# Graph network kernel: accumulating gathers, one block for scans and final part, half chunks in the edge phase

## The diff under test

- Edge phase: the 16 gathers of a chunk signal in two halves. TensorE starts on the first eight and does the transposes, products and even-edge products of quarters 0 and 1 before it waits for the second half. ScalarE stages the next indices after both halves.
- The statistics of all but the last two chunks are aggregated ahead of the last two; the two aggregates are then combined by six small operations.
- z1 of the first seven node groups stays in SBUF; only the other seven go to DRAM and come back. The residual is written and read back in node-group order at the start of the edge phase. The bias b2b is added by groups in the final part and not at once at the start.
- The gathers of the sums add into the tile of the even rows (accumulating DMA), after that tile has been normalized, so the separate add of VectorE goes.
- The final part stands in the block of the scans, each engine going on right behind its last scan step.

```diff
...
-        z1_store = dram("z1_store", [P, NP])
+        z1_store = dram("z1_store", [P, NP // 2])
...
-        s_mrow = sems("s_mrow")
+        s_mrow = [sems("s_mrow_early"), sems("s_mrow_late")]
...
-        z1_part = [late[:, STAGING + (1 + b) * GP:STAGING + (2 + b) * GP] for b in range(2)]
-        assert STAGING + 3 * GP <= NP and NG - AHEAD < C // 2
+        z1_part = late[:, STAGING + GP:STAGING + 2 * GP]
+        KEPT = NG // 2
+        z1_kept = nodes[:, NC * D:NC * D + KEPT * GP]
+        assert STAGING + 2 * GP <= NP and NG - AHEAD < C // 2 and AHEAD < KEPT
...
+        def combined(share):
+
+            mean, var = norm[:, 0:1], norm[:, 1:2]
+            mean1, var1, mean2, var2, apart, tmp = [norm[:, k:k + 1] for k in range(6, 12)]
+            V(nc.vector.tensor_tensor(apart, mean1, mean2, ALU.subtract))
+            V(nc.vector.tensor_scalar(tmp, var2, 1.0 - share, None, ALU.mult))
+            V(nc.vector.scalar_tensor_tensor(mean, apart, share, mean2, ALU.mult, ALU.add))
+            V(nc.vector.scalar_tensor_tensor(tmp, var1, share, tmp, ALU.mult, ALU.add))
+            V(nc.vector.scalar_tensor_tensor(apart, apart, share * (1.0 - share), apart, ALU.mult, ALU.mult))
+            V(nc.vector.tensor_tensor(var, tmp, apart, ALU.add))
...
-                            gather(edge_in[b][:, j, 0:D], h1_table, b, j, s_mrow[b])
+                            gather(edge_in[b][:, j, 0:D], h1_table, b, j, s_mrow[2 * j // J][b])
...
-                    sp.dma_start(z1_store.rearrange("f (g n) -> g f n", n=GP)[g], z1_part[b]).then_inc(s_hzs[b], 16)
+                    sp.dma_start(z1_store.rearrange("f (g n) -> g f n", n=GP)[g - KEPT], z1_part).then_inc(s_hzs, 16)
...
-                sp.wait_ge(s_xb, 1)
                 sp.dma_start(x1_nodes.rearrange("(p i) d -> p i d", i=NC), x_sb).then_inc(s_byp, 16)
-                def turn(t, left=0):
+                for g in range(2, AHEAD + 1):
+                    load_h(g)
+                sp.wait_ge(s_byp, 48)
+                sp.dma_start(x_sb.rearrange("p (g r) d -> p g r d", r=G),
+                             x1_nodes.rearrange("(g p r) d -> p g r d", p=P, r=G)).then_inc(s_xr, 16)
...
-                        pe.wait_ge(s_mrow[b], t * (16 * J) + 16 * J)
+                        pe.wait_ge(s_mrow[0][b], t * (8 * J) + 8 * J)
...
                         product(0)
-                        transposes(2)
                         freed(pe, s_zrc[1 - b], turned(t, b, 1))
                         by_edge(0)
                         product(1)
+                        by_edge(1)
+                        pe.wait_ge(s_mrow[1][b], t * (8 * J) + 8 * J)
+                        transposes(2)
                         transposes(3)
-                        by_edge(1)
                         product(2)
                         by_edge(2)
...
                         copy_t(0)
-                        act.wait_ge(s_mrow[b], t * (16 * J) + 16 * J)
-                        stage(b, J, src_t[:, cols(t, b, J, 2)])
                         copy_t(1)
                         freed(act, s_zs[b], t * 16)
                         copy_z(0)
+                        copy_z(1)
+                        for half in range(2):
+                            act.wait_ge(s_mrow[half][b], t * (8 * J) + 8 * J)
+                        stage(b, J, src_t[:, cols(t, b, J, 2)])
                         copy_t(2)
-                        copy_z(1)
                         copy_t(3)
                         copy_z(2)
                         copy_z(3)
...
-                nc.vector.tensor_tensor(x_sb[:, :, :], x_sb[:, :, :],
-                                        b2b_rows[:, :].unsqueeze(1).broadcast_to([P, NC, D]), ALU.add).then_inc(s_xb, 1)
...
+                dve.wait_ge(s_zb[1], (C // 2 - 1) * Q)
+                V(nc.vector.bn_aggr(norm[:, 6:8], bn[:, 0:(C - 2) * Q * 6]))
                 for b in range(2):
                     first = (C - 2 + b) * Q
                     stats(C // 2 - 1, b, lambda q: slice((first + q) * 6, (first + q + 1) * 6))
                     if b == 0:
                         even_rows(C // 2 - 1, b)
                 dve.wait_ge(s_zb[1], C // 2 * Q)
-                norm_of(dve, s_sd1, bn, E, EP, vecs[:, 1:2], vecs[:, 2:3], s_bn1, True)
+                V(nc.vector.bn_aggr(norm[:, 8:10], bn[:, (C - 2) * Q * 6:C * Q * 6]))
+                combined((C - 2) / C)
+                norm_of(dve, s_sd1, None, E, EP, vecs[:, 1:2], vecs[:, 2:3], s_bn1, True)
...
-                nc.gpsimd.indirect_dma_start(got_sums[:, i, :], None, z_rows_d,
-                                             bass.IndirectOffsetOnAxis(ap=sum_i[:, i:i + 1], axis=0)
-                                             ).then_inc(s_nrow[max(0, g - (NG - 3))], 16)
+                nc.gpsimd.indirect_dma_start(even_rows_n[:, i, :], None, z_rows_d,
+                                             bass.IndirectOffsetOnAxis(ap=sum_i[:, i:i + 1], axis=0),
+                                             compute_op=ALU.add).then_inc(s_nrow[max(0, g - (NG - 3))], 16)
...
+                sp.wait_ge(s_add, C)
+                sp.dma_start(big[:, 0:(NG - KEPT) * GP], z1_store).then_inc(s_xr, 16)
...
-                for g in range(NG - 1):
+                for g in range(NG):
                     stored = nc.gpsimd.value_load(need_i[:, g:g + 1], min_val=3, max_val=C + 2)
-                    pool.wait_ge(s_zrs[1], 16 * (C // 2))
+                    pool.wait_ge(s_evens, g + 1)
                     pool.wait_ge(s_uc, stored)
                     sum_gathers(g)
...
+                def transposed(g):
+                    b = g % 2
+                    if g == 0:
+                        pe.wait_ge(s_nrow[0], 16 * G * (NG - 2))
+                    elif g >= NG - 2:
+                        pe.wait_ge(s_nrow[g - (NG - 3)], 16 * G)
+                    freed(pe, s_ntd, max(0, g - 1))
+                    for i in range(G):
+                        last = nc.tensor.transpose(banks[:, 2 * b * B + i * P:2 * b * B + (i + 1) * P],
+                                                   even_rows_n[:, g * G + i, :], ident[:, :])
+                    last.then_inc(s_nt, 1)
+
+                def multiplied(g):
+                    b = g % 2
+                    pe.wait_ge(s_ntd, g + 1)
+                    if g < 2:
+                        pe.wait_ge(s_uc, C - 1 + g)
+                    else:
+                        pe.wait_ge(s_nzc, g - 1)
+                    for k in range(2):
+                        last = nc.tensor.matmul(bank[4 + 2 * b + k][:, 0:H], w_sum[:, :], sums_t[b][:, k * H:(k + 1) * H],
+                                                start=True, stop=True)
+                    last.then_inc(s_nz, 1)
...
-        with nc.Block() as blk:
-            @blk.gpsimd
-            def _(pool):
-                sum_gathers(NG - 1)
...
-                def part_sums(t, b):
-                    here = cols(t, b, G)
-                    freed(dve, s_nt, group_before(t, b, 2))
-                    nc.vector.tensor_tensor(node_sums[b].rearrange("p (i d) -> p i d", d=HID), even_rows_n[:, here, :],
-                                            got_sums[:, here, :], ALU.add).then_inc(s_nsum, 1)
...
+                for g in range(NG):
+                    if g == KEPT:
+                        dve.wait_ge(s_xr, 32)
+                    dve.wait_ge(s_nz, g + 1)
+                    z1_halves = z1_of(g).rearrange("f (k n) -> f k n", k=2)
+                    nc.vector.tensor_tensor(z1_halves, product_banks(g % 2), z1_halves, ALU.add).then_inc(s_nzc, 1)
+                    dve.wait_ge(s_nzc, g + 1)
                     for k in range(2):
+                        last = nc.vector.bn_stats(bn2[:, (2 * g + k) * 6:(2 * g + k + 1) * 6], z1_halves[:, k, :])
                     last.then_inc(s_nzb, 1)
...
+                for g in range(NG):
+                    here = x_sb[:, g * G:(g + 1) * G, :]
+                    V(nc.vector.tensor_tensor(here, here, b2b_rows[:, :].unsqueeze(1).broadcast_to([P, G, D]), ALU.add))
+                    dve.wait_ge(s_no, g + 1)
+                    nc.vector.tensor_tensor(here, bank[6 + g % 2][:, 0:G * D].rearrange("p (i d) -> p i d", d=D),
+                                            here, ALU.add).then_inc(s_noc, 1)
...
```

More of the change, by code:

```diff
@@ L980, in build @@
         z_rows = [work[:, C * Q * 6 + b * CE // 2:C * Q * 6 + (b + 1) * CE // 2] for b in range(2)]
+        def combined(share):
[7 more added lines that the diff above has]
+            V(nc.vector.tensor_tensor(var, tmp, apart, ALU.add))
         def norm_of(dve, act_done, stats, real, padded, gamma, beta, done, positive):
             mean, var, m2, tmp, scale, shift = [norm[:, k:k + 1] for k in (0, 1, 2, 3, 4, 5)]
-            V(nc.vector.bn_aggr(norm[:, 0:2], stats))
+            if stats is not None:
+                V(nc.vector.bn_aggr(norm[:, 0:2], stats))
             V(nc.vector.tensor_scalar(mean, mean, padded / real, None, ALU.mult))
@@ L1051, in _, with turn @@
```

(135 more changed lines are left out.)

57 lines of the change are left out of this document (19 added, 38 removed).

## The program it belongs to

```python
h = jnp.maximum(_layernorm(x, axis=-1), 0.0)          # x: after the first (attention) layer
# edges
out = jnp.concatenate([h[src], edge_attr], axis=1)    # E x 128
out = out @ W1a + b1a
out = relu(batchnorm over all E rows (out, g1a, be1a))
out = out @ W2a + b2a
out = segment_sum(out, dst, num_segments=N)           # N x 128
# nodes
out = jnp.concatenate([h, out], axis=1) @ W1b + b1b
out = relu(batchnorm over all N rows (out, g1b, be1b))
x = x + out @ W2b + b2b
```

## Baseline

| what | us |
|---|---|
| median of 3 runs | 4785.51 (4783.43 to 4793.38) |
| the profiled execution | 4781.14 |
| its span in the trace | 4779.4 |
| last scan ends | 4656.19 |
| first step of the chain behind the load of z1 starts | 4681.52 |
| aggregate of the second batch norm starts | 4729.60 |
| start of the last add | 4776.14 |

### One profiled run, no edit

How to read it: one execution, slowest core, us unless ns; L and a number is a source line. 1 busy time by engine, 2 the same in 40 slices (tenths; PEclk the granted TensorE clock), 3 DMA queues, 4 the chain that set the end, 5 groups by cost and what they waited for, 6 DMA issues and landing times. The chain is left out here.

```text
span 4779.4 us, 51273 instructions
## 1 busy us (share of the span) xinstructions
PE 2696.3 (56%) x13018; PEld 1767.6 (37%) x13018; DVE 2268.7 (47%) x6967; ACT 1618.1 (34%) x3259; POOL 3282.9 (69%) x3445
## 2 busy tenths in 40 slices
PE   4444444444444444305778777777777777756666
PEld 3334434333443343302333333333333333333335
DVE  6666666666666666653222222222222222377884
ACT  4333222222222222322333333333333333366662
POOL 3777777777777777766777777777777777572240
PEclk7666666666666666656888888888888888855556
DMA  3222222222222222234555444444444444499983
GB/s 82 62 54 54 54 54 54 54 54 54 54 54 54 54 54 54 53 51 135 149 149 147 132 132 132 132 132 132 132 132 132 132 132 132 142 354 348 341 320 119
DMA packets 435139, 571.92 MB, mean 120 GB/s; under 512 B 309037, under 2 KB 313448, under 8 KB 409389
## 3 DMA queue, kind: packets, MB, share of 16 engines
q1 hardware_dynamic: 324988, 451.63, 29.3%
q0 software_dynamic: 109824, 120.01, 12.0%
q10 hardware_dynamic: 304, 0.03, 0.0%
HBM read 293.06 MB, written 278.35 MB: 120 GB/s over the span
## 5 line engine op out<-in xcount | busy, mean ns | idle before, releaser
L278 POOL DMA_INDIRECT work<-node_table,idx x1568 | 1485.2, 947 | 539.7 <-issue 465.6
L278 POOL DMA_INDIRECT big<-h_table,idx x1568 | 1483.1, 946 | 494.7 <-issue 472.3
L711 PE MATMUL banks<-tgt_n,big 128*128 128x98 f32 x3136 | 618.8, 389 | 901.5 <-ACT big L576 901.5
L1279 DVE BATCH_NORM_STATS2 work<-banks 128x512 f32 (+1 forms) x392 | 273.9, 699 | 1440.5 <-PE banks L1122 1440.5
L711 PEld LDWEIGHTS banks<-tgt_n,big 128*128 128x128 f32 x3136 | 602.5, 300 | 918.4 <-ACT big L576 918.4
L1210 ACT COPY big<-banks 128x512 f32<-128x512 f32 x392 | 405.0, 1033 | 794.3 <-PE banks L1126 792.4
L1113 PE MATMUL banks<-ident,big 128*128 128x128 f32 x1568 | 275.6, 318 | 455.5 <-DMA big<-h_table,idx 454.9
L660 DVE SCALAR_TENSOR_TENSOR work<-work,expo 128x65 f32<-128x65 f32 x1568 | 453.6, 289 | 74.9 <-ACT work L587 1.7
L582 ACT ACTIVATE expo<-expd 128x32 f32<-128x32 f32 x98 | 22.5, 229 | 1365.5 <-DVE expd L648 1365.5
L1122 PE MATMUL banks<-big,w1a 128*128 128x512 f32 x784 | 453.8, 663 | 18.1 <-ACT big L1205 18.1
L631 DVE CUSTOM_DVE_ANT_0 big<-banks,big 128x98 f32<-128x98 f32 x1568 | 289.0, 255 | 299.3 <-PE banks L711 299.2
(11 more groups left out here) (237 smaller groups left out, 3118.0 us busy)
## 6 DMA issues: line engine op xcount, KB each, us to landing
z_rows_d<-big SPq DMA_DIRECT2D x98, 1024.0 KB, 4.1
big<-z_rows_d SPq DMA_DIRECT2D x98, 1024.0 KB
att_sums<-work SPq DMA_DIRECT2D x98, 528.0 KB
even_table<-work SPq DMA_DIRECT2D x98, 512.0 KB, 5.8
z_rows_d<-work SPq DMA_DIRECT2D x98, 512.0 KB, 5.5
big<-in_edge_attr_dram SPq DMA_DIRECT2D x97, 512.0 KB
work<-node_table,idx POOLq DMA_INDIRECT x1568
big<-h_table,idx POOLq DMA_INDIRECT x1568
```

Source lines behind the costliest of these rows:

```text
L278: nc.gpsimd.indirect_dma_start(tile, None, table_, bass.IndirectOffsetOnAxis(ap=idx[b][:, i:i + 1], axis=0)).then_inc(signal, 16)
L711: last = nc.tensor.matmul(scores_of(j), hot_t[:, j * P:(j + 1) * P], tgt_n[:, :], start=True, stop=True)
L1279: nc.vector.bn_stats(bn[:, n(q)], bank[2 + q % 2][:, :]).then_inc(s_zb[b], 1)
```

## Expected

GpSimd's gather stream was taken to bound the edge phase and TensorE the final part's groups. Terms: 7 (edge phase) + 31 (behind the scans) - 3 (accumulating gathers) = 35 us gained, giving 4750 us, range 4728 to 4778.

## On the chip

The edit saved 1.0% of the run time.

| | before | after |
|---|---|---|
| median us | 4784.99 (4783.43 to 4793.38) | 4736.85 (4736.59 to 4737.73) |
| ratio to before, 95% interval | | 0.9899 (0.9888 to 0.9911) |
| profiled execution us / its span | 4781.14 / 4779.4 | 4736.6 / 4734.9 |

The account below looks back on a forecast made before the run.

Parts of the forecast that it names:

- Edge phase at the same pace: Edge phase: GpSimd's gather stream keeps its pace; starting TensorE after eight gathers takes about 7 us off what follows the last.
- Early aggregate worth nil: Path to the first batch norm: one long operation leaves, six small ones come, so the gain is nil.
- The final part: Behind the scans: TensorE sets the pace, 2.5 us a group at the high clock, about twice at the low; gain 31 us.
- Accumulating gathers take back 3 us: Sum gathers: adding into the tile makes them finish later, so 3 us are taken off the gain.
- The strongest way to a slower kernel: Scan phase, DMA share 0.97: accumulating gathers stretch it some 25 us, TensorE at low clock, near 4797 us; chance of slower 0.07.

## Looking back

### Why the prediction was right in direction and short in size

**The main cause.** The kernel is 48 us faster mainly because the stretch between the last scan and the batch norm of the nodes fell from 75.8 to 40.4 us. With the final part alone put back into a block of its own, that stretch took 62.7 us and the kernel 4757.18 instead of 4736.85 us: 22.3 of the 35.4 us come from going on without a change of block. TensorE then no longer waits for GpSimd to issue the gathers of the group before the last (12 us) and for the next block to begin (9 us). About 10 us more come from the add that VectorE no longer does for each of the 14 groups: with one more VectorE operation of 1.07 us for a group, two groups ahead, the pace moved from 2.27 to 3.18 us for a group, the stretch to 50.4 us and the kernel to 4746.18 us. The last 3 us no run has measured alone. The kernel before waited 6.53 us for a load of z1 behind the scans, which is gone; against that, its gathers, without the addition, were issued some 4 us sooner, so its own change of block cost less than the 22.3 us.

**Edge phase at the same pace: right.** The prediction said that the stream of gathers sets it, so half chunks only shorten what follows the last gather, by about 7 us. GpSimd issued 802 gathers in 1000 us before and after. With whole chunks put back, the stretch from the last gather to the first scan grew by 6.9 us and the kernel took 4745.51 us.

**Early aggregate worth nil: nearly right in the result, wrong in its reason.** The prediction took one long operation and six small ones to weigh the same. They don't: the aggregate over 2352 values took 10.77 us, and what replaced it on the path was 0.37 us and six operations of 0.2 us, so the norm is ready 9 us earlier by this alone. With the early aggregate taken out, the kernel still took 4737.88 us, 1.0 us more, and the kernel before took 1.9 us more beside these runs than beside the changed kernel's; the turn from the last gather to the first scan grew by 1.8 us. That so little was left is luck and not the balance that the prediction saw. The rest had been given back to a wait that the prediction did not look for: the scans start behind a store of the last even rows, and that store, issued earlier, comes right behind four loads of 1 MB and lands after 12.27 us; issued 9.2 us later, it landed after 4.07. The Trainium skill (DMA: Bandwidth & Descriptors, "Queues, rings and completion order") states that on each DMA engine descriptors are consumed in ring order. By that rule a store waits behind loads that SyncE issued before it, and the 12.27 against 4.07 us agree. No run here separates that order from plain sharing of the DMA engines. Putting the store first, though, won only 4.4 us in that turn and 2.2 us in the median (4.1 with the 1.9 us that the kernel before took more beside that run), because the loads then came later and the first ReLUs waited for them. The loads are the second limit there.

**The final part: the right place and the right engine, priced too high.** The prediction had TensorE set the pace (2.5 us a group at the high clock, the first two groups at the low one: 40 us for fourteen groups) and 31 us gained; the trace gave 35.4. TensorE does set it, busy for all of the 20 us from 4660 us on, but at 2.27 us a group: its 0.98 + 1.52 us are the time from the start of a group's transposes to the end of its product where TensorE had been waiting. With the groups in a row that time is 2.43 us, and the next transposes start 0.16 us before the product ends. And TensorE, with hardly a gap behind the scans, had the high level of its clock by 4651 us, before its first product for the sums. So the fourteen groups took it 33.2 us (4648.88 to 4682.07). VectorE's 2.2 us were right: it took 2.20 us where the product was ready early. The term as a whole was 4.4 us too small.

**Accumulating gathers take back 3 us: wrong.** With gathers that only overwrite, the kernel took 4736.40 us against 4736.85, and the scans the same 464 us. They cost GpSimd 1.54 instead of 0.94 us each and twice the queue time, but the last group's gathers are issued by 4674.1 us and TensorE takes that group up only at 4678.1 us, with no wait for them. The strongest way to a slower kernel, that accumulation stretches the scan phase by some 25 us because the DMA share is already 0.97, did not come true (its 25 us were worked out from no row): the scans took 463.7 us before and 464.2 us after, so a high DMA share was not what set their pace. In the chain of waits the scans are a loop of scan, transposes and ReLU, which VectorE, TensorE and ScalarE pass to one another.

**The sum.** 35 us were forecast and the spans show 44.5: 4.4 more in the final part, 3 for the gathers that cost nothing, 1.7 more at the turn to the scans, and small differences of 0.9 and -0.5 us elsewhere. The medians differ by 48, as the profiled execution of the kernel before (4781.14 us) lay below its median (4784.99).

### What to carry to other kernels

A change of block between two phases costs more than its own switch: the other engines wait for the slowest queue of the phase before, here GpSimd's gathers, and the start of the next phase's work is lost, 22 us in this kernel, some 4 of them because its gathers accumulate. The pace of an engine is read from start to start and not from the sum of durations: TensorE's transposes and product last 0.93 and 1.67 us here, yet a group takes 2.27. Before pricing an operation that leaves the path, look at what is issued next to it: a result that is ready earlier may only find its store queued behind loads. And an engine that is handed work for the next group ahead of this group's product has to get it two groups early, or the two engines take turns: 8 us for a group instead of 3.2.

### What had not been expected of the hardware

- One aggregate of batch norm statistics is slow on VectorE: 0.37 us over 48 values a partition, 0.92 over 168, 10.56 over 2304 and 10.77 over 2352, about 4.5 ns for each further value ((10.77 - 0.92) / (2352 - 168)).
- An accumulating gather of 128 rows of 512 bytes keeps GpSimd for 1.54 us and lands after a median of 7.7 us; the same gather without the addition takes 0.94 us and lands after 4.9. Accumulating also came with 4.4 times the packets (12,096 against 2,720 in the scan phase) at the same bytes.
- The change of block kept GpSimd idle for 9.51 us in the run with the separate final part and for 8.42 us in the kernel before. In the last 4 us of the first (4664 to 4668 us) no engine worked and no DMA moved data.
